# Delta rule on one core: the level of 16 in 32x32 tiles, log decays spread by a transfer

**Trace summary.** How to read it: one execution, slowest core, us unless ns; L and a number is a source line. 1 busy time by engine, 2 the same in 40 slices (tenths; PEclk the granted TensorE clock), 3 DMA queues, 4 the chain that set the end, 5 groups by cost and what they waited for, 6 DMA issues and landing times. The chain is left out here.

```text
span 2786.8 us, 57499 instructions
## 1 busy us (share of the span) xinstructions
PE 2571.8 (92%) x17114; PEld 1893.2 (68%) x17179; DVE 1737.0 (62%) x4210; ACT 1465.7 (53%) x4198; POOL 1039.7 (37%) x3038
## 2 busy tenths in 40 slices
PE   5999999999999999999999969995888886999998
PEld 4788888888888888888888835553333333555554
DVE  4677777777777777777777635543677764454442
ACT  2677777777777777777777611110455551111111
POOL 3466666666666666666666411101000000010000
PEclk9999999999999999999999979997799998999999
DMA  2112111111212112112111130001223314222322
GB/s 74 32 46 52 47 47 42 47 47 40 51 48 51 48 40 51 47 40 50 46 39 40 36 114 1 1 0 19 43 47 55 53 27 107 48 44 28 59 44 40
DMA packets 296040, 124.95 MB, mean 45 GB/s; under 512 B 121040, under 2 KB 290640, under 8 KB 295728
## 3 DMA queue, kind: packets, MB, share of 16 engines
q1 hardware_dynamic: 295728, 121.22, 20.1%
HBM read 80.46 MB, written 23.72 MB: 37 GB/s over the span
## 5 line engine op out<-in xcount | busy, mean ns | idle before, releaser
L1011 DVE SCALAR_TENSOR_TENSOR dr_conv<-PS,dr_cw,dr_conv 128x256 f32<-128x256 f32 x1185 | 571.2, 482 | 239.6 <-ACT dr_conv L855 209.4
L1151 PE MATMUL PS<-Xc,dr_Wp 128*128 128x262 f32 x1584 | 440.8, 401 | 11.0 <-PEq L645 6.4
L1151 PEld LDWEIGHTS PS<-Xc,dr_Wp 128*128 128x128 f32 x1584 | 272.4, 192 | 46.8 <-issue 10.6
L855 ACT ACTIVATE dr_conv<-PS,dr_cw 128x256 f32<-128x256 f32 x395 | 191.7, 485 | 180.3 <-PE PS L1151 180.3
L757 POOL TENSOR_TENSOR dr_Dm<-dr_Db 32x14 f32<-32x14 f32 (+6 forms) x896 | 227.4, 254 | 82.4 <-DMA dr_Db<-dr_am 21.8
L761 POOL TENSOR_TENSOR dr_Db<-dr_Db,dr_Dm 32x14 f32<-32x14 f32 (+6 forms) x896 | 230.9, 258 | 71.0 <-POOL dr_Dm L757 0.3
L192 POOL TENSOR_TENSOR n_rstd<-n_rstd,half 128x4 f32<-128x4 f32 x16 | 16.9, 1057 | 644.0 <-DVE n_rstd L148 644.0
L2006 ACT ACTIVATE at_PT<-PS 128x512 f32<-128x512 f32 (+3 forms) x384 | 170.2, 488 | 124.1 <-PE PS L1923 101.8
L2025 DVE TENSOR_REDUCE at_mx<-PS 128x1 f32<-128x128 f32 (+7 forms) x256 | 181.1, 751 | 85.7 <-PE PS L1896 84.0
L2273 PE MATMUL PS<-XT,ex_W 128*128 128x512 f32 x512 | 230.8, 593 | 0.0
L2331 ACT ACTIVATE do_sg<-PS 128x512 f32<-128x512 f32 x80 | 47.7, 596 | 317.7 <-PE PS L2273 317.7
(11 more groups left out here) (259 smaller groups left out, 5922.2 us busy)
## 6 DMA issues: line engine op xcount, KB each, us to landing
dr_am<-dr_AM SPq DMA_DIRECT2D x64, 256.0 KB, 2.3
dr_Tm<-dr_t SPq DMA_DIRECT2D x64, 256.0 KB, 2.8
dr_Xm<-dr_x SPq DMA_DIRECT2D x64, 256.0 KB, 3.4
do_cwB<-do_cw_rows SPq DMA_DIRECT2D x64, 256.0 KB, 8.1
dr_Wp<-in_L_W_qkv SPq DMA_DIRECT2D x96, 64.0 KB, 1.9
at_qs<-at_QP SPq DMA_DIRECT2D x96, 64.0 KB
at_ks<-at_QP SPq DMA_DIRECT2D x96, 64.0 KB
ex_W<-in_w SPq DMA_DIRECT2D x16, 256.0 KB, 5.1
```

Of the source, the lines that this page charges most:

```text
L855: nc.scalar.activation(conv[:, kind, hh::2, :], bank[i % 2][:, 0:B * CW].rearrange("p (b n) -> p b n", b=B)[:, :, 0:P], ACT.Copy, scale=cw ...
L1011: ins = nc.vector.scalar_tensor_tensor(out, src[:, :, j:j + P], cw[:, w, hh, kind, j:j + 1], out, ALU.mult, ALU.add)
L1151: last = nc.tensor.matmul(bank[i % 2][:, 0:B * CW].rearrange("p (b n) -> p b n", b=B), Wp[:, w, k, kind, hh, :], Xc[:, (c + 2) % NC, k, :, ...
```

**Timings so far.**

| what | value |
|---|---|
| median of three runs | 2787.0 us |
| the profiled execution: its own time, its span in the trace | 2788.64 us, 2786.8 us |
| TensorE busy, whole span | 2571.8 us (92%) |
| TensorE, VectorE, ScalarE, GpSimd busy in the 400 us from 1000 to 1400 us | 396.08, 286.05, 298.47, 243.82 us |
| granted TensorE clock in that stretch | 1.00 of full speed |
| one slot, from one meeting of state and keys to the next (999.96 and 1023.30 us) | 23.34 us |
| GpSimd idle before L780 (norms), 65 times, ended by VectorE's L1058 for 51.6 us | 52.4 us |

**Task.**

```python
def step(S, inp):                      # one token; S is 128x128 per batch and head
    qt, kt, vt, gt, bt = inp
    S = S * jnp.exp(gt)[..., None, None]
    v_old = jnp.einsum('bhk,bhkv->bhv', kt, S)
    delta = (vt - v_old) * bt[..., None]
    S = S + jnp.einsum('bhk,bhv->bhkv', kt, delta)
    ot = jnp.einsum('bhk,bhkv->bhv', qt, S)
    return (S, ot)
```

**Change tried.** The level of 16 uses 32x32 tiles on the diagonal: Lv is 32 wide, the masks are 16 wide, and the products go to TensorE by tile_position. ScalarE copies this level before the exponentials, and VectorE copies the level of 32 before the third convolution. The running sums are stored once to memory, a row of 512 per slot; SyncE asks for the row of the next slot, spread to all partitions, after the right sides are made; GpSimd masks it in place; ScalarE reads it from SBUF. sum_decays, Sel and GT go.

```diff
                 def sum_decays(s, c, hp):
-                    pe.wait_ge(k_copied.sem, k_copied.after(s))
-                    nc.tensor.matmul(bank[7][:], ident16[:], causal16[:], start=True, stop=False, skip_group_check=True)
-                    for hh in range(2):
-                        last = nc.tensor.matmul(...)
+                def decays_from_memory(s):
+                    sp.wait_ge(exp_ready.sem, exp_ready.before(s))
+                    settled()
+                    sp.wait_ge(rhs_ready.sem, rhs_ready.after(s))
+                    settled()
+                    sp.dma_start(Gm[:].rearrange("p u n -> p (u n)"),
+                                 A_g[ds(s + 1, 1), :].rearrange("a n -> (a n)").partition_broadcast(P)).then_inc(decay_in.sem, 16)
                 def pair_of_heads(q, par, more):
                     for c in range(NC):
                         s = q * NC + c
+                        decays_from_memory(s)
                         if more or c < NC - 1:
                             am_to_memory(s, c)
+                def mask_decays(s):
+                    pool.wait_ge(decay_in.sem, decay_in.after(s))
+                    settled()
+                    nc.gpsimd.affine_select(out=Gm[:], in_=Gm[:], compare_op=ALU.is_ge, fill=NEG, base=0,
+                                            pattern=[[0, U], [1, P]], channel_multiplier=-1).then_inc(decay_ready.sem, 1)
                             squares(s, c)
                             base_case(s, 1, BLK // 2)
+                            mask_decays(s)
                             norms(s)
-                        last = nc.scalar.activation(Ex[:, u, :], bank[7][:, u * P:(u + 1) * P], ACT.Exp,
+                        last = nc.scalar.activation(Ex[:, u, :], Gm[:, u, :], ACT.Exp,
                                                     bias=vecF[:, 1, u:u + 1])
                             square_z(s)
+                            copy_level(s, c, 4)
                             exp_decays(s)
-                            copy_level(s, c, 4)
                             scale_v(s, c)
+                            mask_level(s, 5)
                             convolve(s, 2, side(par, c, 2))
-                            mask_level(s, 5)
                         if l == 4:
-                            for u in range(2):
-                                l1, _ = halves(Lv[:, 2 * gi + u:2 * gi + u + 1, :], 16)
-                                last = nc.vector.tensor_tensor(l1[:, 0], b[:, u * 64:(u + 1) * 64]..., level_masks..., ALU.mult)
+                            last = nc.vector.tensor_tensor(Lv[:, us, 0:16], b[:, 0:32]..., mask16..., ALU.mult)
-                            settled()
+                        settled()
                             if l == 4:
-                                last = nc.tensor.matmul(b[:, u * 64:(u + 1) * 64]..., A[:, v, :], t1[:, 0], start=True, stop=True)
+                                for r in range(0, P, 32):
+                                    last = nc.tensor.matmul(b[r:r + 32, u * 16:(u + 1) * 16], A[r:r + 32, v, r:r + 32],
+                                                            T[r:r + 32, v, r:r + 16], start=True, stop=True, tile_position=(r, r))
-                        if l > FIRST:
-                            settled()
+                        settled()
                             if l == 4:
-                                nc.tensor.matmul(b[:, 128 + u * 64:128 + (u + 1) * 64]..., x[:, v, :], l1[:, 0], start=True, stop=True)
-                                last = nc.tensor.matmul(b[:, 256 + u * 64:256 + (u + 1) * 64]..., Lv[:, v, :], x2[:, 0], ...)
+                                for r in range(0, P, 32):
+                                    at = 256 + u * 64 + r // 2
+                                    nc.tensor.matmul(b[r:r + 32, at:at + 16], x[r:r + 32, v, r:r + 32], Lv[r:r + 32, v, 0:16],
+                                                     start=True, stop=True, tile_position=(r, r))
+                                for r in range(0, P, 32):
+                                    at = 384 + u * 64 + r // 2
+                                    last = nc.tensor.matmul(b[r:r + 32, at:at + 16], Lv[r:r + 32, v, :], x[r:r + 32, v, r + 16:r + 32],
+                                                            start=True, stop=True, tile_position=(r, r))
-                            sum_decays(s, c, q + 1 if c == NC - 1 else q)
-                            turn_z(s, exp_ready.after(s))
+                            turn_z(s, k_copied.after(s))
...
+                sp.wait_ge(rows_set, 4)
+                rows = A_g[0:SLOTS, :].rearrange("(q c) (b hh n) -> hh q (c b) n", c=NC, b=B, hh=2)
+                for hh in range(2):
+                    sp.dma_start(rows[hh], Grows[hh::2]).then_inc(g_stored, 16)
+                sp.wait_ge(g_stored, 48)
```

More of the change, by code:

```diff
@@ L227, in delta_rule @@
 def delta_rule(nc, tools, bank, cst, X, x_loaded, Xc, Acc, A_qkv, A_ab, A_conv, A_alog, A_dt, A_onorm, A_wo):
-    ident, half, cumsum_mask, ones, ident16, causal16, level_masks = cst
+    ident, half, cumsum_mask, ones, ident16, causal16, mask16, fold32 = cst
     with ExitStack() as ctx:
@@ L251, in delta_rule @@
         vecB_all = sb("vecB_all", [P, SLOTS + 2, 3, U])
-        Sel = sb("Sel", [P, H + 2, P], BF16)
-        GT = sb("GT", [P, NC, B * P], BF16)
+        Gm = sb("Gm", [P, U, P])
         QK = sb("QK", [P, RING, 2, U, P])
@@ L261, in delta_rule @@
         rq = sb("rq", [P, RING, U])
-        Lv = sb("Lv", [P, U, P])
+        Lv = sb("Lv", [P, U, 32])
         W5 = sb("W5", [P, U, 32])
@@ L281, in delta_rule @@
         spread_done = sem("spread_done")
-        split_steps = sem("split_steps")
+        g_stored = sem("g_stored")
         G_turned = sem("G_turned")
-        sel_steps = sem("sel_steps")
         rows_cleared = sem("rows_cleared")
@@ L318, in load_out @@
             sp.dma_start(Wo[:, w], A_wo[ds(q * 2 * DK, 2 * DK), :].rearrange("(h p) n -> p h n", p=P)).then_inc(Wo_in, 16)
+        A_g = nc.dram_tensor("dr_g", (SLOTS + 1, U * P), F32, kind="Internal").ap()
         with ExitStack() as ctx1, nc.Block() as block:
@@ L333, in delta_rule @@
             beta = sb1("beta", [P, NC * B, H])
[L334 to L337, removed]
+            Grows = sb1("Grows", [H, NC * B, P])
             n0 = BlockNorm(nc, tools, ctx1, "n0", ident, half, X, None, None, bank[6:8], depth=4)
@@ L353, in _ @@
                     load_out(sp, 0, w)
+                sp.wait_ge(rows_cleared, 1)
+                sp.dma_start(A_g[SLOTS:SLOTS + 1, :], zeros[0:1].rearrange("p u n -> p (u n)")).then_inc(g_stored, 16)
+                sp.wait_ge(rows_set, 4)
[3 more added lines that the diff above has]
+                sp.wait_ge(g_stored, 48)
             @block.gpsimd
@@ L358, in _ @@
                 nc.gpsimd.memset(zeros[:], 0.0).then_inc(zeros_set, 1)
-                nc.gpsimd.memset(GT[:], 0.0).then_inc(rows_cleared, 1)
                 n0.pool_x(pool, 0)
@@ L370, in _ @@
                 ins.then_inc(rows_cleared, 1)
-                nc.gpsimd.tensor_copy(Lv[:], ident[:].rearrange("p (a n) -> p a n", a=1).broadcast_to([P, U, P]))
+                nc.gpsimd.tensor_copy(Lv[:], fold32[:].rearrange("p (a n) -> p a n", a=1).broadcast_to([P, U, 32]))
             @block.tensor
@@ L396, in _ @@
                 nc.tensor.matmul(bank[2][:, 0:NC * B * H], ones[:], gf, start=True, stop=True).then_inc(sums_ready, 1)
-                pe.wait_ge(split_steps, 6)
+                pe.wait_ge(G_neg, 1)
                 for t in range(NC * B):
-                    last = nc.tensor.matmul(bank[4 + t // 4][0:3 * H, (t % 4) * P:(t % 4 + 1) * P],
-                                            G3[:, t, :, :].rearrange("p a h -> p (a h)"), ident[:], start=True, stop=True)
+                    last = nc.tensor.transpose(bank[4 + t // 4][0:H, (t % 4) * P:(t % 4 + 1) * P], nG[:, t, :], ident[:])
                 last.then_inc(G_turned, 1)
@@ L431, in _ @@
                 act.wait_ge(G_turned, 1)
-                act.wait_ge(rows_cleared, 1)
                 for n in range(4):
-                    nc.scalar.activation(GT[0:3 * H, 2 * n:2 * n + 2, :].rearrange("p c n -> p (c n)"), bank[4 + n][0:3 * H, :],
-                                         ACT.Copy).then_inc(rows_set, 1)
+                    nc.scalar.activation(Grows[:, 4 * n:4 * n + 4, :].rearrange("p t n -> p (t n)"), bank[4 + n][0:H, :],
+                                         ACT.Copy, scale=-1.0).then_inc(rows_set, 1)
             @block.vector
@@ L446, in _ @@
                 n0.dve_norm_x(dve, 3)
[L447 to L452, removed]
                 dve.wait_ge(ab_ready, 1)
@@ L476, in _ @@
                 nc.vector.tensor_scalar(nG[:], running, -1.0, None, ALU.mult).then_inc(G_neg, 1)
[L478 to L487, removed]
                 dve.wait_ge(G_exp, 2)
@@ L504, in _ @@
                 dve.wait_ge(G_neg, 1)
-                dve.wait_ge(rows_cleared, 2)
```

(68 more changed lines are left out.)

**Predicted.** TensorE, busy 99% of a 23.3 us slot, was taken to bound the kernel by its instruction order. 23 us gained less 19 for late slots, plus 1 from setup, made 5 us: 2782 us, range 2752 to 2815.

**Effect.** New time over old: 1.0334, so slower.

The changed kernel takes 2881.68 us (median of four runs, 2873.7 to 2888.74), beside 2788.43 us before on the same chip: a ratio of 1.0334, 95% interval 1.0305 to 1.0364. It is 93 us slower; the forecast was 2782 us.

The account below looks back on a forecast made before the run.

Parts of the forecast that it names:

- The gain of the level: TensorE's delta rule: 3.1 us become 2.2 to 2.9 us; 0.4 us a slot kept, 23 us over 57 slots.
- the removed products count: TensorE's delta rule: the decay products were counted within the 3.1 us that give way, offering 0.2 to 0.9 us a slot.
- ScalarE keeps part of TensorE's gain: ScalarE's chain from the level's copy to ZT: not all of TensorE's offer gets through, 0.4 us a slot kept.
- The late slots: Decays requested behind the next weights land some 4 us late, delaying norms, scaling and z: about 2.7 us in 7 slots, 19 us.
- the select (0.63 us) fits into GpSimd's wait ahead of the norms (0.8 us): GpSimd ahead of the norms: the 0.63 us select fits into an existing wait of 0.8 us, so nothing was charged.
- The setup: Work ahead of the slots: gives 1 us back.
- My strongest way to the slower side: ScalarE's chain keeps all of TensorE's gain, only the late slots remain: 2806 us; slower was given 0.35.

**Why the prediction was wrong.**

**The main cause.** The decays' new way made the kernel slower by 130 us, against 37 us that the tiles gained: with the tiles alone it took 2751.9 us, with both 2881.7. Three repairs, one on top of the other, account for it. Asking for the decays ahead of the next pair's weights took off 54 us, a select of one column instead of 128 took off 33 us (that kernel and the next leave the masked decays out of the computation), and asking for them only when the base case's blocks had landed took off 39 us; at 2756.0 us nothing was left that the intervals tell from the tiles alone.

**The gain of the level: right in kind, too small.** I offered 0.2 to 0.9 us a slot and kept 0.4. The new level takes 1.8 us instead of 3.1 with the decay products, an offer of 1.3 us, and an undisturbed slot is 0.89 us shorter (22.45 instead of 23.34). I had priced a small pass at 16 to 23 ns from the level of 32; the first 32 passes took 18 ns each, the 64 behind them, on the same four tile positions, 11 ns each (0.71 us), and no run shows why these two differ. The Trainium skill, page "TensorE: Matmul & The Clock Gate", section "Wait — 56ns, not 53.3ns?", says that starts never come closer than about 25 ns however small the product, and names no tile positions there; over several tiles the trace does not agree, and the measurement decides.

**That the removed products count: wrong.** I had offered TensorE the 0.43 us of the decay products too. An undisturbed slot takes 22.39 us with them on TensorE and 22.45 us without. That ScalarE keeps part of TensorE's gain was right, and it was this part: in the undisturbed slot read after the change TensorE waits 0.43 us for the scaled z behind an unbroken row of ScalarE's work, and never did before. I had looked for it at the normed ZT, where the wait did not grow. From 200 to 1400 us the waits for the scaled z come to 68.7 us, but not all of that is ScalarE's work: ahead of them it had itself waited 37.5 us for GpSimd's factors.

**The late slots: the place was right, the price was not.** I had 2.7 us in seven slots, 19 us. The requests did start behind the weights, but those slots took 30.4 us instead of 23.4, 49 us in all; asking earlier gave back 54 us, 33 of them in these slots. Three steps failed. I had the decays 4 us late, and in the slot read after the change GpSimd waited 7.1 us for them. I let only the turning of z wait, while the second half of the level of 32 waits as well, behind VectorE, which stood 8.25 us for the norms. And I left out what idle time does to TensorE: after 5.3 and 2.7 us of it the granted clock fell to 0.50, the lower of two levels, and the output products took 3.78 us instead of 1.99. With products put into those waits the clock stayed at 1.00 and six late slots fell from 31.6 to 29.6 us although TensorE did more. The Trainium skill, on the same page, section "Part 1: The HAM clock gate (the "warmup" mystery)", says that the array's clock is throttled by default and released by activity; the trace agrees.

**That the select (0.63 us) fits into GpSimd's wait ahead of the norms (0.8 us): this step sank the sum.** I took the wait for room that stays. It was the rest of a loop: blocks come in, GpSimd inverts them, the result goes to memory and back, and only then are the next blocks asked for. By the rows of before that loop takes 22.05 us, so it had 1.3 us to spare in a slot of 23.34 us and 0.4 us in one of 22.45. The select adds 0.63 us, and the decays' transfer beside the blocks, for which I had put nothing, another 0.6 us or so: 23.3 us. The median slot after was 23.2 us. So the loop set the slot, and each late landing of the stores (over 2.3 us in 31 slots after, 33 before) came through to TensorE as idle time, and after most of the longer ones as a lower clock. Over the slots of 400 us TensorE was idle 35 us and ran at 0.95 of its clock, where before it was idle 4 us at 1.00. On the old level the same decays cost 56 us instead of 130, 46 of them in the third-chunk slots: the longer slot left the loop more room.

**The sum.** Between the forecast change (5 us faster) and the measured one (93 us slower) lie 98 us. By the repairs in their order 72 us are the loop's (33 and 39), 35 us the late slots' (54 instead of 19), and 14 us go the other way (37 gained instead of 23); the 5 us left are not told from the scatter of the runs. The setup, a term of 1 us in the forecast, gave back 3.8 (first right sides at 86.25 us instead of 90.06), which is contained in these figures.

**My strongest way to the slower side** kept the late slots and lost the gain, 2806 us. It was the wrong rival: the gain came, and was lost to a loop that I had not added up.

**What to carry to other kernels.**

Before work is put into an engine's wait, follow that engine's own loop round, transfers and requests included, and set its length against the slot that will be left: a wait that a shorter slot takes away is no room. A request belongs in the queue by when its data is wanted, not by where its code fits, and not beside a transfer that a loop waits for. A longer wait of TensorE can cost more than its length: behind waits of 2.6 us (ended at 1074.5 us) and 2.7 us (at 554.9 us) the granted clock was 0.50, and behind the second eight products took 3.78 us instead of 1.99. Not every wait does: behind one of 0.43 us it stayed at 1.00, and so it did behind another of 2.6 us (at 524.5 us).

**What the runs showed of the hardware.**

- 64 passes of 32x32 with 16 columns, on four tile positions, took 0.71 us, 11 ns each; 32 such passes ahead of them took 18 ns each, the 16 passes of the level of 32 (two positions, 32 columns) 21 ns each.
- A transfer of 256 KB asked for about 0.9 us behind a read of 32 KB in small blocks (the median) moved that read's landing from 3.1 to 3.7 us; asked for 3.1 us behind it, when it had landed, it left the landing at 3.05 us.
- In one late slot the granted clock fell to 0.50 during 5.3 us without a product and did not rise while TensorE was partly idle; past 562 us, after some 7 us of work almost without a gap, it did.
